# Products on zeros left out of both fronts of a three-part transformer block

**Profile.** One profiled execution on the slowest core, in us unless ns is written; L12 is line 12 of the kernel. 1 busy time (PEld: TensorE's weight loads), 2 busy tenths in 40 slices (PEclk: granted clock), 3 DMA queues, 4 the chain that ended last, 5 costly groups with the idle time before them and its releaser, 6 DMA issues.

```text
span 599.4 us, 11028 instructions
## 1 busy us (share of the span) xinstructions
PE 539.6 (90%) x3522; PEld 338.8 (57%) x3546; DVE 425.6 (71%) x1423; ACT 260.3 (43%) x430; POOL 89.8 (15%) x208
## 2 busy tenths in 40 slices
PE   6979999878798999999999999999988876899995
PEld 2856778653454555555555555555533653577774
DVE  5786989764776776767687676767800697689873
ACT  2643212234554555465555546554576241121212
POOL 2320000011601122121212112121222050000000
PEclk8789999987998999999999999999999898899998
DMA  9775100000161000000000000000000440000002
GB/s 190 142 226 177 43 1 3 1 2 2 44 238 55 2 26 29 28 25 11 23 26 26 29 28 25 12 20 28 0 2 1 126 112 1 1 3 2 1 3 70
DMA packets 25094, 26.70 MB, mean 45 GB/s; under 512 B 6704, under 2 KB 18576, under 8 KB 25040
## 3 DMA queue, kind: packets, MB, share of 16 engines
q1 hardware_dynamic: 24176, 25.63, 15.1%
q10 hardware_dynamic: 864, 0.36, 0.2%
HBM read 17.04 MB, written 8.78 MB: 43 GB/s over the span
## 4 chain that ended last, share of the span: by engine, by line
PE 69%; DVE 18%; issue 5%; ACT 4%; DMA 2%; SPq 1%; DVEq 0%; POOL 0%; ACTq 0%
PE ps L1520 12%; PE ps L1585 11%; PE ps L1236 10%; PE ps L1558 9%; PE ps L1320 6%; PE ps L1335 4%; DVE mxh L1078 3%; PE ps L1350 2%; DVE summed L1075 2%; PE ps L1516 2%; DVE xn L802 2%; PE ps L1227 2%; ACT probs L717 2%; PE ps L1162 1%; DMA x<-in_L_attn_x 1%
## 5 line engine op out<-in xcount | busy, mean ns | idle before, releaser
L717 ACT ACTIVATE probs<-ps 128x1024 f32<-128x1024 f32 (+2 forms) x192 | 148.2, 810 | 116.5 <-PE ps L1558 116.4
L1078 DVE TENSOR_REDUCE mxh<-ps 128x1 f32<-128x512 f32 (+2 forms) x176 | 117.4, 690 | 46.3 <-PE ps L1520 44.5
L1520 PE MATMUL ps<-Kst,Qst 120*128 120x512 f32 (+3 forms) x384 | 132.1, 410 | 7.1 <-DVE mxh L1078 3.9
L1520 PEld LDWEIGHTS ps<-Kst,Qst 120*128 120x128 f32 x384 | 66.5, 191 | 64.5 <-DVE mxh L1075 23.3
L1558 PE MATMUL ps<-Qst,Kst 121*128 121x512 f32 (+3 forms) x384 | 95.6, 355 | 1.9 <-ACT probs L717 1.7
L1075 DVE CUSTOM_DVE_ANT_0 summed<-ps,maskf 128x384 f32<-128x384 f32 (+1 forms) x128 | 76.0, 620 | 22.3 <-PE ps L1520 20.3
L490 POOL TENSOR_SCALAR_AFFINE_SELECT probs<-probs 128x256 f32<-128x256 f32 x128 | 52.0, 406 | 220.9 <-ACT probs L717 220.2
L1585 PE MATMUL ps<-probs,Vst 128*32 128x512 f32 (+3 forms) x768 | 81.8, 498 | 1.2 <-POOL probs L490 1.2
L1558 PEld LDWEIGHTS ps<-Qst,Kst 121*128 121x128 f32 x384 | 67.0, 190 | 22.5 <-ACT probs L717 7.3
L1236 PE MATMUL ps<-onehot,xp 128*128 128x512 bf16 (+1 forms) x251 | 68.8, 399 | 9.9 <-DVE onehot L878 8.5
L878 DVE TENSOR_SCALAR onehot<-iotab,posm 128x128 bf16<-128x128 bf16 (+1 forms) x352 | 60.1, 248 | 0.1
(11 more groups left out here) (179 smaller groups left out, 625.1 us busy)
## 6 DMA issues: line engine op xcount, KB each, us to landing
wgn<-in_L_ffn_gate_up_proj SPq DMA_DIRECT2D x8, 384.0 KB, 5.6
guT_d<-gus SPq DMA_DIRECT2D x6, 384.0 KB, 2.8
gus<-guT_d SPq DMA_DIRECT2D x6, 384.0 KB, 6.0
Kst<-kn_d SPq DMA_DIRECT2D x28, 64.0 KB
Qst<-qn_d SPq DMA_DIRECT2D x28, 64.0 KB
wdn<-in_L_ffn_down_proj SPq DMA_DIRECT2D x8, 192.0 KB, 5.9
dnT_d<-dns SPq DMA_DIRECT2D x6, 192.0 KB, 3.9
dns<-dnT_d SPq DMA_DIRECT2D x6, 192.0 KB, 6.9
```

The lines of the kernel that those rows point to most:

```text
L717: e.activation(probs[n % RING][:, 2 * b:2 * b + 2, lo:BANK], ps[:, 2 * b:2 * b + 2, lo:BANK], ACT.Exp, scale=SCALE).then_inc(probs_ready, 1)
L1078: e.tensor_reduce(to, s.rearrange("p (q k) -> p q k", k=w), AX.X, ALU.max).then_inc(mx_ready, 1)
L1520: ins = e.matmul(ps[:, bank, i * w:(i + 1) * w], Qst[p][h][0:ROWS, column(b, jt * P):column(b, jt * P) + P], Kst[p][h][0:ROWS, column(b, o ...
```

**Timings so far.**

- median of 3 runs: 598.95 us
- the profiled execution's own time / its span: 601.41 us / 599.4 us
- TensorE busy: 539.6 us, 90%
- VectorE busy: 425.6 us, 71%
- ScalarE busy: 260.3 us, 43%
- chain that ended last: TensorE 69%, VectorE 18%, issue 5%, ScalarE 4%
- mean granted TensorE clock: 0.962
- products on zeros of `idle_work`: 94 records, 28.3 us, mean 425 ns, median 379 ns

**Computes.**

```python
x = x + 0.5 * ffn(layernorm(x))    # 32 experts, top 8, capacity 128, F = 96
x = x + attn(layernorm(x))         # 16 heads of 8, 32 shared rotary dims, causal
x = x + 0.5 * ffn(layernorm(x))

def ffn(x):                        # x: 2048 x 128
    topw, topi = top_k(softmax(x @ gate_weight.T), 8); topw /= topw.sum()
    pos = running count of each expert's tokens        # over 128: dropped
    buf[expert, pos] = x
    gate, up = split(buf @ gate_up_proj)
    eo = (silu(gate) * up) @ down_proj
    return sum over the 8 choices of topw * eo[expert, pos]
```

**Modification.** All products on zeros among the transpositions, logits, weight transpositions and positions of the two mixtures are left out: 22 in the first mixture and 48 in the second. The 12 at the very start, the 16 after the first mixture and the 5 in the attention's preparation stay, as do the products on zeros that open or close sums. No real work and no wait changes.

```diff
--- before.py
+++ after.py
@@ -1151,11 +1151,10 @@
                 for _ in range(times):
                     e.matmul(ps[:, bank, :], zerosb[:, 0:P], zerosb[:, :], start=True, stop=True, skip_group_check=True)
 
-            def turn(n, i, src, idle=0):
+            def turn(n, i, src):
 
                 g = YORDER[i] if n == 1 else i
                 e.wait_ge(xnT_ready, n * NG + i + 1)
-                idle_work(i % RING, idle)
                 if n != 2:
                     e.wait_ge(xn_ready, (n - n // 3) * NT + (i + 1) * TG)
                 for q in range(TG):
@@ -1170,20 +1169,18 @@
                 if after:
                     after(NG - 1)
 
-            def logits(k, g, idle=1):
+            def logits(k, g):
 
                 if g >= RING:
                     e.wait_ge(lg_copied, k * NG + g - RING + 1)
-                idle_work(LBANK[k][g % RING], idle)
                 e.wait_ge(xnT_ready, 3 * k * NG + g + 1 + RING)
                 for t in range(g * TG, (g + 1) * TG):
                     ins = e.matmul(ps[:, LBANK[k][g % RING], t * E:(t + 1) * E], xnT[:, t * P:(t + 1) * P], gateT[:, :], start=True, stop=True)
                 ins.then_inc(logits_done, 1)
 
-            def turn_weights(c, idle=1):
+            def turn_weights(c):
 
                 e.wait_ge(w_copied, 2 * c + 1)
-                idle_work(4, idle)
                 e.wait_ge(nat_in[c % WRING], 32 * (c // WRING + 1))
                 for q in range(2 * CE):
                     ins = e.transpose(ps[:, 4 + q // CE, (q % CE) * F:(q % CE + 1) * F], wgn[c % WRING][:, q, :], ident[0:F, 0:F])
@@ -1372,14 +1369,14 @@
             e.wait_ge(consts_in, 32)
             e.wait_ge(gate_in, 16)
             e.transpose(ps[:, 2, 0:E], gate_n[:, :], ident[0:E, 0:E]).then_inc(gate_turned, 1)
-            turn(0, 0, xn, 4)
-            turn(0, 1, xn, 3)
+            turn(0, 0, xn)
+            turn(0, 1, xn)
             e.wait_ge(gate_copied, 1)
             logits(0, 0)
             turn_weights(0)
-            turn(0, 2, xn, 1)
+            turn(0, 2, xn)
             logits(0, 1)
-            turn(0, 3, xn, 2)
+            turn(0, 3, xn)
             logits(0, 2)
             turn_weights(1)
             logits(0, 3)
@@ -1627,21 +1624,17 @@
                     t = g * TG + q
                     ins = e.matmul(ps[:, 2 + g % RING, q * D:(q + 1) * D], xnT[:, t * P:(t + 1) * P], wat[:, 4, :], start=True, stop=True)
                 ins.then_inc(wo_done, 1)
-            turn(3, 0, xn, 20)
-            turn(3, 1, xn, 4)
-            logits(1, 0, 2)
-            turn(3, 2, xn, 4)
-            logits(1, 1, 2)
-            turn(3, 3, xn, 4)
-            logits(1, 2, 2)
-            logits(1, 3, 2)
-            idle_work(0, 2)
+            turn(3, 0, xn)
+            turn(3, 1, xn)
+            logits(1, 0)
+            turn(3, 2, xn)
+            logits(1, 1)
+            turn(3, 3, xn)
+            logits(1, 2)
+            logits(1, 3)
             positions(1, 0)
-            idle_work(0, 2)
             positions(1, 1)
-            idle_work(0, 2)
             positions(1, 2)
-            idle_work(0, 2)
             positions(1, 3)
             experts(1)
```

**Effect.** Slower: a run takes 0.81% more time than it did.

The change makes the kernel slower: 604.15 us median (600.97 to 607.21, 8 runs) against 598.79 us of the kernel before beside it, ratio 1.0081 with a 95% interval of 1.0049 to 1.0113. In a second measurement, beside one of the experiments, it was 602.66 us against 598.66, ratio 1.0057 (1.0032 to 1.0081). The forecast was 600.0 us, 597.8 to 603.8. Medians here are of all executions, while ratios and their intervals leave out executions over 1.5% above the fastest of their kernel, which are two, 607.57 and 607.66 us, both of the kernel with zeros 8 columns wide.

The account below looks back on a forecast made before the run. It took VectorE to bound the second front, with three products on zeros on the first front's chain, and the clock as counterweight. Terms -1.0 + 1.0 + 0.7 + 0.4 = +1.1 us gave 600.0 against 598.95, range 597.8 to 603.8.

Parts of the forecast that it names:

- The direct gain: In the first front, three products on zeros leave the chain, 0.43 + 0.22 + 0.39 us: about 1.0 us gained.
- The second front: In the second mixture's front the clock falls as TensorE idles; low-level logits and transpositions slightly outlast VectorE: 1.0 us lost.
- The first front: In the first mixture's front, gaps before 21 us may delay the clock's recovery by about 3.3 us: 0.7 us lost.
- The first gatherings: At the first gatherings, a longer low clock than the about 3.3 us in either kernel: 0.4 us lost in all.
- the strongest way to a slower end: Clock low through the first front to 32 us: 4.5 us lost there, 2 in the second mixture; 606 us.

Follow-up runs that it names:

- the first three experiments: From the kernel before (599.19 us): only second mixture's zeros out, 601.65 us; only first mixture's out, 602.51; all kept but 8 columns wide, 603.47.

**Why the prediction was right about the direction and too low in size.**

**The main cause.** The products on zeros held TensorE's clock up. Without them TensorE runs its small float32 transpositions and logits at the low of its two levels (granted clock 0.50, 1.2 GHz): in three of four traces from about 10 to 30 us in the first front, and in all four for 17 us in the second, where the kernel before had been at the full 2.4 GHz from 21.6 us on in the first and throughout the second. A group of logits takes 1.56 us at the low level and 0.82 us at the full one. With the zeros of the first mixture alone put back the kernel took 601.65 us against 599.19; with those of the second alone, 602.51 us. Each mixture loses by itself, the second by 0.44% and the first by 0.46%, and where the zeros of a mixture are back its front is at full clock: in the second for the whole front, in the first from 13.1 us on in one trace and from 21.6 us in the kernel before. With all 70 products in their places but 8 columns wide in place of 512 the kernel still took 603.47 us against 599.19, ratio 1.0056, which points to their work and not to their place in the list.

**The direct gain (forecast 1.0 us): nearly right.** Three pieces of work on zeros on the chain, 0.43, 0.22 and 0.39 us, were to go. Two traces have a low stretch of the same 10.2 us in the first front, the kernel before and a variant with no zeros in the fronts. From the first normalised group to the first buffer they take 29.4 and 28.7 us, and between the first two buffers 10.9 and 10.8: about 0.9 us gained in all. The forecast counted the removed products as 26.5 us, each by its own 379 ns; they overlap in TensorE, and those on record (62 of 70) occupied 18.4 us. Of that the chain gave back about 0.9 us, as nearly all of it lay off the chain.

**The second front (forecast 1.0 us lost): right in size, not in when the clock comes back.** It was expected that TensorE, idle ahead of the first transposition, would fall to half speed, and that its logits would then outlast VectorE by about 1 us. All four traces without these products took 16.90 us from the first normalised group to the first masking of positions, against 15.96: 0.94 us. The forecast had the clock back as soon as TensorE was saturated; it stayed low for 17 us, with TensorE busy 13.57 of 16 us, to about the first masking. That cost no more, since VectorE sets the pace for most of this stretch (14.04 of 16 us busy).

**The first front (forecast 0.7 us lost): the step that failed.** The recovery of the clock was expected to slip by one stretch of about 3.3 us, at the price of one group of logits. In three of four traces without the zeros it came at 30.4 to 31.1 us: half speed lasted 20.4 to 20.5 us, against 10.2 us in the kernel before, with TensorE counted busy for 10.00 of the 10 us between 20 and 30. Transpositions, logits, weight transpositions and positions all stood on the chain at half speed. From the first normalised group to the first buffer these three took 31.3 to 32.0 us, against 29.4 before, a loss of 1.9 to 2.6 us net of the saved products. Against the fourth, which has none of the zeros either but recovered at 20.4 us and took 28.7 us, it is 2.6 to 3.3 us. So the mechanism was named but its term was sized at about a quarter. The case set aside as the strongest way to a slower end, half speed through the whole front with 606 us, is what mostly happened, at a smaller price than the 4.5 us that it was given. With the first mixture's zeros in place the recovery was no fixed point either: in one trace it came at 13.1 us, and the stretch took 27.0 us.

**The first gatherings (forecast 0.4 us in all): too low where the low stretch was long.** After each front the first buffers of tokens are gathered. In the second mixture the first gathering took 8.6 us with none of its products at half speed, 8.6 to 8.8 us in four traces with 2.3 to 3.7 us at half speed, 9.1 us with 4.8 us and 9.5 us with 5.7 us; with none low, VectorE, which makes the one-hot matrices, was busy for 5.52 of 6 us there and TensorE for 3.72. The second gathering took 12.7 to 12.8 us with one low stretch of 3.4 us and 13.7 to 13.9 us with one of 6.8 us. The change got the long ones in one profile and the short ones in the other. With zeros in TensorE's empty time ahead of the first gathering that one took 8.60 us, but the second 13.94 us. The forecast also had no term for the second gathering of the first mixture: two of the four traces without that mixture's zeros, one of the change among them, had a low stretch of 3.4 us from about 48 us on and took 12.4 us from the first buffer to the second, and the five others, without it, 10.7 to 11.1 us. That is 1.5 us, and in these two traces a good third of what the first mixture lost. The other way, one trace of the change had its first gathering there wholly at full clock, in 6.98 us where all others took 7.8. Whether the missing zeros bring about the stretch at 48 us is not shown.

**The sum.** Over the traces the first mixture costs about 3 us more (122.9 us in the mean of four traces without its zeros, 119.8 of two with them), and the second about 2 us (122.1 in the mean of four, 120.0 of two). That is 5 us, beside medians of 5.4 and 4.0 us more in the two measurements. The traces of one kernel spread widely, 122.3 and 124.7 us for the first mixture of the change, so this is rough. The trace with 8-column zeros, left out here, took 119.7 and 121.2 us and would make it 4.4 us. The forecast of 1.1 us more, 600.0 us, had the sign right; the first median, 604.15 us, lies just above the range that ended at 603.8, and the second, 602.66 us, inside it.

**What stays open.** With the zeros kept but 8 columns wide the kernel lost 0.56% (0.23% to 0.90%), which speaks against the altered list of instructions as the cause (were it the cause, at most 0.3% should have been left) but not with the whole of its interval. How often the first front recovers early is not known from one trace per run; but without the first mixture's zeros alone the median execution was at half speed for 51.6 us by its mean clock, against 41.8 us before, and that is about the 10 us more that the late recovery has. Why the clock came back at 20.4 us in one trace and at 30.4 to 31.1 us in three, with the same instructions in the front, is open.

**What to carry to other kernels.**

Work on zeros that fills TensorE's idle time can be worth its place though it computes nothing: before taking it out, look at the granted clock of the stretches around it, and price all TensorE work of the stretch at the low level, not only the piece that waits now. Ask then which engine sets the pace there: where VectorE did, 17 us at half speed cost 0.9 us, and where TensorE did, 10 us more cost 2 to 3 us. Whole executions say the same: without the second mixture's zeros the median execution spent 23 us more at half speed and took 2.5 us longer, and without the first's 10 us more and took 3.3 us longer. A high busy share does not promise that the clock will come back.

**What the runs showed of the hardware that was not expected.**

TensorE's busy share and the clock part company. With 52 products, most of them small float32 transpositions and logits, and 10.00 of 10 us counted as busy, the clock stayed at 0.50 from 20 to 30 us. It rose at 30.4 us; the bf16 products of the positions, up to 384 columns wide, had run from 26.9 to 30.1 us. But wide products were not needed: with no zeros in the front either, and zeros only ahead of the first gathering, it rose at 20.4 us, in the middle of float32 transpositions and logits, 3.6 us before the first product of the positions:

```profile
20.00:21.00 1.00, 1.00 (x9) 1.00 (x9) 0.00 (x0) 0.73 (x3) 0.00 (x0) 0.78 0.88 242
```

The Trainium skill (TensorE: Matmul & The Clock Gate, section "What's actually happening") says that the throttled state is the default and that activity releases it; the two levels 0.50 and 1.00 agree with the traces, but being counted as busy by the profile was not enough to release it from 20 to 30 us.

The time of one and the same program follows its mean clock. Turned into time at the low level, twice (1 - clock) times the span, the change's executions in the second measurement spend a median of 70.8 us there against 41.8 us before. A straight line through its 12 executions gives 0.27 us of run time for each such us (correlation 0.89), one through the 23 executions of the kernel before beside them 0.43 (0.89), and one through the 29 of the kernel before beside the first three experiments 0.39 (0.89). That the kernel before shows it as well means that this relation alone does not tell whether the missing zeros act through the clock.

The same kernel had three low stretches in its first 62 us in one profile (9.9 to 30.4, 37.2 to 40.7, 47.5 to 50.9) and one in the other (10.6 to 31.1). The same section of the Trainium skill says that the monitor runs freely and does not start anew with the kernel, so that the number of slow products varies from run to run; the two profiles agree with that.
